# Perceiver layer with mixture of experts: the second matrix of the experts halved by output columns, with a new order ahead of the experts and at the end

### What does this kernel compute?

```python
x = x + xattn(layernorm(x), ctx, mask)          # 25088 keys, only masked blocks count
x = x + attn(layernorm(x), Wqa, Wqb, Wkva, Wkvb, Wout)   # 16 heads, causal
x = x + ffn(layernorm(x), ...)

# ffn: E = 8 experts, top 2, 40 places per expert and choice, D = 1024, F = 4096, rank 32
probs = softmax(xt @ gate_w); top_p, top_i = top_k(probs, 2)
for k in range(2):
    buf = rows of xt put into (expert, place)
    h = gelu(buf @ w1 + b1)
    y = h @ w2 + b2 + gelu(buf @ wd) @ wu
    out = out + y[expert, place] * keep * w
sh = gelu(xt @ sw1 + sb1) @ sw2 + sb2 + gelu(xt @ swd) @ swu
out = out + 0.2 * sh
```

### What does the change do?

Six things change. A half of `w2` now holds all 512 hidden rows of a step and 512 output columns, so it adds to one bank of PSUM. TensorE gets filling matmuls whose result nobody reads, around the second and third layernorm. The residual, the statistics and the normalisation ahead of the experts go tile by tile, ScalarE and VectorE convert the first halves of weights at other places in their order, and TensorE makes the positions inside the first half of the shared expert. Four memsets go to GpSimd. The shared expert's adapter is multiplied in fp32r with stacked high and low parts (98 rows) in place of float32 (33 rows), with the parts made at half 20 of the last expert. The end is done by output halves: the rows are split one half at a time, and combined in the order 0, 2, 1, 3.

```diff
             if kind == "w2":
-                return w2[bass.ds(e, 1)].rearrange("a (k x j p) d -> k x p (a j) d", x=2, j=2, p=P)[k, x]
+                return w2[bass.ds(e, 1)].rearrange("a (k j p) (x d) -> k x p (a j) d", x=2, j=4, p=P)[k, x]
...
@@ SyncE, last expert @@
+                if n == 4:
+                    for g in range(3):
+                        sp.dma_start(swub_raw[g * AR:(g + 1) * AR].rearrange("p a b -> p (a b)"), swu).then_inc(swub_in, 16)
...
@@ ScalarE @@
+                if n == 20 and isinstance(e, int) and e == E - 1:
+                    act.wait_ge(swub_in, 80)
+                    nc.scalar.activation(wub_st[:, :, :], swub_raw, ACT.Copy).then_inc(swub_hi_done, 1)
...
-            layernorm_sd(2)
-            layernorm_drain(2, 1.0, fT)
...
             act.sem_inc(gelu_done, 1)
+            act.wait_ge(wout_used, H)
             half(0, 0)
+            for t in range(NT):
+                act.wait_ge(ln_var_ready[2], t + 1)
+                nc.scalar.activation(ln_sd[:, t:t + 1], ln_var[:, t:t + 1], ACT.Sqrt).then_inc(ln_sd_ready[2], 1)
+            drain(0, 0)
+            drain(0, 1)
+            act.wait_ge(lnT_act[2], 2)
+            tokens_hi(0)
+            rows_of_tile_hi(0)
+            drain(1, 0)
+            act.wait_ge(lnT_act[2], 3)
+            act.wait_ge(lnT_dve[2], 1)
+            tokens_hi(1)
+            rows_of_tile_hi(1)
+            half(0, 1)
             act.wait_ge(gate_ps, 1)
             nc.scalar.activation(logT, ps[0:E, 4, 0:TOK], ACT.Copy).then_inc(logT_ready, 1)
-            half(0, 1)
...
-            rows_hi(E + 1)
+            act.wait_ge(comb_ps, 4 * E)
+            for a in range(2):
+                act.wait_ge(y_half, a + 1)
+                nc.scalar.activation(y_s[0][:, a, :], ps[0:SLOTS, 4 + a, :], ACT.Copy).then_inc(y_half_hi, 1)
@@ VectorE @@
+            dve.wait_ge(wout_tile, 1)
+            residual(0)
+            tile_stats(0)
+            dve.wait_ge(wout_used, H)
+            residual(1)
+            nc.vector.memset(gate_swd[:, :, E:AR], 0.0).then_inc(gate_zeroed, 1)
+            tile_normal(0)
+            tile_stats(1)
+            tile_normal(1)
...
+            tokens_lo(0)
+            dve.wait_ge(lnT_ps[2], 4)
+            nc.vector.tensor_scalar(fT[:, 4:8, P:2 * P], ps[:, 3, :].rearrange("p (c q) -> p c q", c=4), 1.0, None, ALU.mult)\
+                .then_inc(lnT_dve[2], 1)
             dve.wait_ge(b1T_ready, 1)
             half(0, 0)
+            tokens_lo(1)
...
+            rows_of_tile_lo(0)
             dve.wait_ge(log_ps, 1)
...
-            half(0, 1)
-
+            rows_of_tile_lo(1)
             dve.wait_ge(pos_ps, 1)
...
                     .then_inc(sel_ready, 1)
+            half(0, 1)
...
@@ GpSimd: memsets of ct_e, the rest of y_all, ga_st, gs_st @@
@@ TensorE @@
+            def fill(bank, count):
+
+                for _ in range(count):
+                    mm(ps[:, bank, 0:TOK], cst[:, 0:P], b1T[:, 0:TOK], start=True, stop=True)
+
             def layernorm_turn(n, hN=hN):
                 for t in range(NT):
+                    if n == 2:
+                        fill(6, 3 if t else 8)
                     pe.wait_ge(ln_h_ready[n], t + 1)
...
+                if n == 2:
+                    fill(6, 2)
...
+            fill(4, 17)
             layernorm_turn(1)
...
-                        for j in range(2):
-                            for a in range(2):
-                                mm(ps[0:SLOTS, 4 + a, :], hid_s[part][:, k % 2, 2 * x + j, :], hi[:, j, a * HALF:(a + 1) * HALF],
-                                   start=(k == 0 and x == 0 and j == 0 and part == 0), stop=False)
+                        for j in range(4):
+                            mm(ps[0:SLOTS, 4 + x, :], hid_s[part][:, k % 2, j, :], hi[:, j, :],
+                               start=(k == 0 and j == 0 and part == 0), stop=False)
...
                             if w is lo:
                                 pe.wait_ge(w_lo_done, NHALF * e + n + 1)
+                                if j == 1 and isinstance(e, int) and e == 0 and n == 0:
+                                    positions()
...
-                        pe.wait_ge(swub_in, 32)
+                        pe.wait_ge(swub_stacked, 2)
+                        pe.wait_ge(pads_set, 4)
                         for r in range(2 * NT):
-                            mm(ps[:, S_BANKS[r], :], gs[:, (r // 2) * P:(r // 2 + 1) * P], swub_sb[:, r % 2, :],
-                               start=True, stop=False)
+                            last = mm(ps[:, S_BANKS[r], :], gs_st[:, (r // 2) * P:(r // 2 + 1) * P], wub_st[:, r % 2, :],
+                                      start=True, stop=False)
+                        last.then_inc(swub_used, 1)
...
-            combine(E, range(2 * NT), S_BANKS)
+            pe.wait_ge(ct_ready, E + 1)
+            for r in (0, 2, 1, 3):
+                pe.wait_ge(y_half_ready, r % 2 + 1)
+                for part in range(2):
+                    last = mm(ps[:, S_BANKS[r], :], ct_e[:, (r // 2) * P:(r // 2 + 1) * P], y_s[part][:, r % 2, :],
+                              start=(part == 0), stop=(part == 1))
+                last.then_inc(comb_ps, 1)
```

More of the change, by code:

```diff
@@ L235, in build @@
         ga_st = sb("ga_st", [3 * AR + 2, SLOTS], F32R)
+        gs_st = sb("gs_st", [3 * AR + 2, TOK], F32R)
         late = sb("late", [P, 6480])
@@ L246, in build @@
         wub_raw = late_part(3072, [2, HALF], rows=3 * AR + 2)
-        swub_sb = late_part(4352, [2, HALF], rows=AR + 1)
+        swub_raw = late_part(4352, [2, HALF], rows=3 * AR + 2)
         ga = late_part(5376, [SLOTS], rows=AR)
@@ L292, in build @@
         wout_hi_done, wout_lo_done = sem("wout_hi_done"), sem("wout_lo_done")
-        wout_used = sem("wout_used")
+        wout_used, wout_tile = sem("wout_used"), sem("wout_tile")
+        pads_set = sem("pads_set")
         x2_ready = sem("x2_ready")
@@ L312, in build @@
         wub_hi_done, wub_stacked = sem("wub_hi_done"), sem("wub_stacked")
+        swub_hi_done, swub_stacked, swub_used = sem("swub_hi_done"), sem("swub_stacked"), sem("swub_used")
+        y_half, y_half_hi, y_half_ready = sem("y_half"), sem("y_half_hi"), sem("y_half_ready")
         hid_hi_done, hid_ready = sem("hid_hi_done"), sem("hid_ready")
@@ L338, in half_view @@
         def half_view(v, n):
-            return v.rearrange("p (c f) -> p c f", c={"w1": 8, "w2": 2, "s1": 8, "s2": 2}[HALVES[n][0]])
+            return v.rearrange("p (c f) -> p c f", c={"w1": 8, "w2": 4, "s1": 8, "s2": 2}[HALVES[n][0]])
         block = stack.enter_context(nc.Block())
@@ L382, in _ @@
             sp.dma_start(wd_sb, wd[0].rearrange("(c p) r -> p c r", p=P)).then_inc(wd_in, 16)
-            sp.dma_start(swub_sb[0:AR].rearrange("p a b -> p (a b)"), swu).then_inc(swub_in, 16)
-            sp.dma_start(swub_sb[AR:AR + 1].rearrange("p a b -> p (a b)"), sb2.rearrange("(a d) -> a d", a=1))\
-                .then_inc(swub_in, 16)
             sp.wait_ge(gate_ps, 1)
@@ L416, in _ @@
                 load(E - 1, n, E - 1, n + RAW)
-            for t in range(NT):
-                for a in range(2):
-                    sp.wait_ge(out_ready, 2 * t + a + 1)
+                if n == 4:
+                    for g in range(3):
+                        sp.dma_start(swub_raw[g * AR:(g + 1) * AR].rearrange("p a b -> p (a b)"), swu).then_inc(swub_in, 16)
+                    for g in range(2):
+                        sp.dma_start(swub_raw[3 * AR + g:3 * AR + g + 1].rearrange("p a b -> p (a b)"),
+                                     sb2.rearrange("(a d) -> a d", a=1)).then_inc(swub_in, 16)
+            for a in range(2):
+                for t in range(NT):
+                    sp.wait_ge(out_ready, 2 * a + t + 1)
                     sp.dma_start(out_v[:, t, a * HALF:(a + 1) * HALF], x_sb[:, t, a * HALF:(a + 1) * HALF])\
@@ L528, in half @@
                     expert_rows_hi(e + 1)
+                if n == 20 and isinstance(e, int) and e == E - 1:
+                    act.wait_ge(swub_in, 80)
+                    nc.scalar.activation(wub_st[:, :, :], swub_raw, ACT.Copy).then_inc(swub_hi_done, 1)
+                    act.wait_ge(gs_ready, 1)
+                    nc.scalar.activation(gs_st[0:AR, :], gs[0:AR, :], ACT.Copy).then_inc(swub_hi_done, 1)
+                    nc.scalar.activation(gs_st[2 * AR:3 * AR, :], gs[0:AR, :], ACT.Copy).then_inc(swub_hi_done, 1)
                 if n == 34:
@@ L534, in half @@
                     act.wait_ge(wub_in, 80 * e + 80)
+                    if isinstance(e, int) and e == E - 1:
+                        act.wait_ge(swub_used, 1)
                     nc.scalar.activation(wub_st[:, :, :], wub_raw, ACT.Copy).then_inc(wub_hi_done, 1)
@@ L555, in half, with drain, tokens_hi, rows_of_tile_hi @@
                         nc.scalar.activation(hid_s[0][:, k % 2, :, :], hid, ACT.Copy).then_inc(hid_hi_done, 1)
-            layernorm_sd(2)
-            layernorm_drain(2, 1.0, fT)
```

(120 more changed lines are left out.)

### What did one profiled run look like?

How to read it: one execution, slowest core, us unless ns; L and a number is a source line. 1 busy time by engine, 2 the same in 40 slices (tenths; PEclk the granted TensorE clock), 3 DMA queues, 4 the chain that set the end, 5 groups by cost and what they waited for, 6 DMA issues and landing times.

```text
span 1217.6 us, 19626 instructions
## 1 busy us (share of the span) xinstructions
PE 1167.9 (96%) x7362; PEld 931.1 (76%) x7362; DVE 931.4 (76%) x954; ACT 812.6 (67%) x1002; POOL 0.2 (0%) x4
## 2 busy tenths in 40 slices
PE   4996999996999999999999999999999999999998
PEld 3445577775988788788879887887887798889875
DVE  5113344448699879978997999799789979997994
ACT  1110243334888688958887886889588868878882
POOL 0000000000000000000000000000000000000000
PEclk9997999998999999999999999999999999999998
DMA  7505100063599989999998999899999989998980
GB/s 258 250 1 226 50 1 1 1 207 98 178 363 384 345 292 361 384 299 330 364 376 271 357 384 352 279 362 386 299 329 365 378 270 357 385 353 282 357 335 35
DMA packets 206991, 331.89 MB, mean 273 GB/s; under 512 B 15722, under 2 KB 165565, under 8 KB 206190
## 3 DMA queue, kind: packets, MB, share of 16 engines
q1 hardware_dynamic: 206958, 331.44, 78.0%
HBM read 330.36 MB, written 1.05 MB: 272 GB/s over the span
## 4 chain that ended last, share of the span: by engine, by line
PE 81%; DVE 11%; issue 4%; ACT 3%; DMA 1%; SPq 0%; DVEq 0%; ACTq 0%
PE ps L1222 15%; PE ps L1209 12%; PE ps L1214 8%; PE ps L1227 8%; PE ps L1254 7%; PE ps L1237 7%; DVE w_lo L807 6%; PE ps L1129 4%; PE ps L1023 2%; PE ps L994 2%; PE ps L1101 1%; DVE x_sb L800 1%; PE ps L1183 1%; PE ps L1069 1%; ACT w_hi L517 1%
## 5 line engine op out<-in xcount | busy, mean ns | idle before, releaser
L807 DVE TENSOR_TENSOR w_lo<-raw,w_hi 128x2048 fp32r<-128x2048 f32 x288 | 655.4, 2287 | 78.9 <-ACT w_hi L517 76.4
L517 ACT ACTIVATE w_hi<-raw 128x2048 fp32r<-128x2048 f32 x288 | 549.3, 1913 | 141.9 <-PE ps L1227 64.1
L1209 PE MATMUL ps<-xs_hl,w_hi 128*128 128x160 f32 x2048 | 321.7, 255 | 0.0
L1209 PEld LDWEIGHTS ps<-xs_hl,w_hi 128*128 128x128 f32 x2048 | 315.9, 189 | 5.3
L1214 PE MATMUL ps<-w_lo,xs_hl 128*80 128x256 f32 x1024 | 289.6, 283 | 0.6
L1214 PEld LDWEIGHTS ps<-w_lo,xs_hl 128*80 128x80 f32 x1024 | 154.7, 151 | 6.4 <-DVE w_lo L807 3.6
L1222 PE MATMUL ps<-w_hi,hid_hi 128*80 128x512 f32 x512 | 141.2, 397 | 0.0
L1222 PE MATMUL ps<-w_hi,hid_lo 128*80 128x512 f32 x512 | 139.2, 393 | 0.0
L1227 PE MATMUL ps<-w_lo,hid_hi 128*80 128x512 f32 x512 | 138.9, 393 | 0.0
L1222 PEld LDWEIGHTS ps<-w_hi,hid_lo 128*80 128x80 f32 x512 | 75.6, 148 | 43.0 <-DVE hid_lo L823 1.3
L1227 PEld LDWEIGHTS ps<-w_lo,hid_hi 128*80 128x80 f32 x512 | 75.7, 148 | 42.7
(11 more groups left out here) (233 smaller groups left out, 1276.5 us busy)
## 6 DMA issues: line engine op xcount, KB each, us to landing
raw<-in_L_ffn_w_dram SPq DMA_DIRECT2D x256, 1024.0 KB, 6.1
raw<-in_L_ffn_sw_dram SPq DMA_DIRECT2D x32, 1024.0 KB, 6.7
ring<-in_L_attn_Wout_dram SPq DMA_DIRECT2D x4, 2048.0 KB, 15.1
ring<-in_ctx_dram SPq DMA_DIRECT2D x2, 2048.0 KB, 9.3
ring<-in_L_attn_Wkvb_dram SPq DMA_DIRECT2D x1, 4096.0 KB, 24.0
ring<-in_L_attn_Wqb_dram SPq DMA_DIRECT2D x1, 3072.0 KB, 17.4
late<-in_L_ffn_wu_dram SPq DMA_DIRECT2D x24, 128.0 KB
arena<-in_L_attn_Wkva_dram SPq DMA_DIRECT2D x1, 1280.0 KB, 16.3
```

The source lines that it names most:

```text
L517: nc.scalar.activation(w_s[0][:, n % SPLIT, :], raw[:, n % RAW, :], ACT.Copy).then_inc(w_hi_done, 1)
L807: nc.vector.tensor_tensor(w_s[1][:, n % SPLIT, :], raw[:, n % RAW, :], w_s[0][:, n % SPLIT, :].bitcast(F32), ALU.subtract).then_inc(w_lo_d ...
L1209: last = mm(two_parts[:, x, j].rearrange("p h s -> p (h s)"), hi[:, c, j * P:(j + 1) * P], xs_hl[:, c].rearrange("p h s -> p (h s)"), star ...
```

### What were the times without the change?

| | |
|---|---|
| time, median of 3 runs | 1218.82 us (1218.7 to 1219.77) |
| the profiled execution: time | 1219.44 us |
| its span | 1217.6 us |
| PE busy | 1167.9 us (96%) |
| DVE busy | 931.4 us (76%) |
| ACT busy | 812.6 us (67%) |
| mean granted clock of TensorE | 0.984 of full speed |
| transfers | 331.89 MB, mean 273 GB/s |
| one stretch of 114 us in the experts (434 to 548) | PE busy 113.91, DVE 102.07, ACT 92.25 us; 341 GB/s |

### What was predicted before the run?

TensorE was taken to bind the expert loop (busy 113.9 of 114 us); savings 3.6 + 4.5 + 3.5 + 2.5 = 14.1 gave 1204.7, raised for VectorE's 1.5 us extra work to 1205.8 us, range 1201.5 to 1211.5.

### What happened to the run time?

The kernel now needs 1.2% less time.

The changed kernel takes 1204.3 us (median of 4 runs, 1203.48 to 1205.18), the kernel before 1218.76 us in the same session (1217.27 to 1219.77): ratio 0.988, 95% interval 0.9868 to 0.9892, so 14.5 us less. The forecast was 1205.8 us.

What follows compares the result with a forecast made beforehand.

Steps and rivals of the forecast that it cites:

- Second layernorm: Ahead of its turns, 17 filling matmuls bring full clock: 1.8 us from the turns and 1.8 from the first projection, 3.6.
- Routing stage: Ahead of the experts: two weight conversions (2.29 us each) moved, tile 0 started during the last projection; gather 4.5 us earlier.
- Shared adapter: In the last expert: 3.16 us of float32 matmuls become four of 0.23 us; 2.2 to 4 us saved, taken as 3.5.
- the low clock behind them may go: Behind the shared adapter's float32 matmuls: the low clock may vanish too, part of the 2.2 to 4 us.
- VectorE's extra work in the last expert: VectorE, nearly full in the last expert's rounds, gets 1.5 us more to do; forecast moved from 1204.7 to 1205.8 us.
- End: Rows split by output half hide half of the low part (1.22 us) and of the 1.02 us copy, some adding: 2.5 us.
- Expert loop: No gain or loss: twelve 512-column matmuls into one bank cost nothing more, and ScalarE's waits end on TensorE, not transfers.
- the forecast's way to a slower kernel: Expert loop: one bank costs 20 ns more per matmul, 31 us over 1536, ending near 1236 us; slower given 0.04.
- Its comparison: Loop before: 256-column matmuls, eight in a row per bank (121 ns), against 512-column on alternating banks (231); both carry some 15 ns.

### Why the prediction held in sum, and where its terms were off

The main cause of the 14.5 us is that at four places outside the six middle experts TensorE waited less, ran at full clock or needed fewer passes: 4.7 us in the routing stage ahead of the experts (5.0 up to the gather), 3.45 behind the second layernorm, 3.1 at the shared adapter in the last expert and 2.9 at the end. In the routing stage, putting VectorE's conversion of one half of weights back ahead of the selection costs 3.4 us, and taking out the filling matmuls costs 2.1 us. These two add up to more than the stage gained, so they are not shares of it.

- **Second layernorm, forecast 3.6 us:** measured 3.45. The mechanism was right: TensorE idled 8.74 us, the turns took 3.68 us at half clock and the projection 8.89; with the filling matmuls (the fills) 1.96 and 7.14. Its size is less firm than the forecast put it: in the profiled execution of the changed kernel without these fills only the turns were slow (1.7 us lost in all), since the full clock was back in the window from 106 us, before the projection. The Trainium skill, "TensorE: Matmul & The Clock Gate", section "What's actually happening", says that the same kernel can come to full speed after a different number of matmuls from run to run. The trace agrees as far as it goes: 8.89 and 7.14 us for the same 32 matmuls, in two kernels that give TensorE the same work up to there.
- **Routing stage, forecast 4.5 us:** measured 5.0 up to the gather and 4.7 up to the experts. The forecast named two conversions of 2.29 us taken out of the way and an earlier start of tile 0, and gave the fills in this stage no term. Putting back one conversion costs 3.4 us: 2.2 us later for the gather, and 1.2 more in the gather, where the granted clock fell to half behind an idle stretch of 3.15 us. That holds in the new order only. In the kernel before, the positions (each token's place at its expert, which the selection also needs) left TensorE at 298.41 us and the conversion ended at 298.85, so moving the conversion alone would have won some 0.4 us (an estimate from these two rows). The positions had to come earlier too, and they did, inside the first half of the shared expert; the granted clock there was 0.51 in the window from 292 to 294 us before, and 1.00 after. What the positions, the order by tiles and the clock are worth each was not run. Without the fills of this stage the gate's products take 5.79 us, at half clock, in place of 3.64, which accounts for their 2.1 us; they took 3.64 in the kernel before too.
- **Shared adapter, forecast 3.5 us (2.2 to 4):** 2.70 for the products and 1.68 for the shared products behind them, 4.4, and then 1.3 given back ahead of it. The 2.7 is shown: with float32 on 33 rows again the products take 3.63 us. The forecast took 3.16 us for them from a row that holds seven of their eight passes. The step that failed is "the low clock behind them may go", read as a result of these products: with the same products put back the clock stayed full, and so it did on 98 rows. The 1.68 us were lost in the profiled execution before, at a granted clock of 0.5 from 1190 to 1193 us; whether the change removed that or the next execution would not have had it stays open. That this part came out as forecast is luck as far as the runs show.
- **VectorE's extra work in the last expert, up to 1.5 us, of which the forecast's total took 1.1:** measured 1.28. TensorE waited 1.25 us for a low part, and without that work the stretch is 1.42 us shorter. So with the adapter in float32 on 33 rows the kernel is only 1.46 us longer in all, and on 98 rows 0.96: of the 2.70 us gained by fp32r half is paid back to get the parts.
- **End, forecast 2.5 us:** measured 2.9. With `w2` by rows and the rest of the new end kept, 0.84 of it is lost and 2.1 stay. The forecast counted hidden steps alone and left out the clock: in the profiled execution before, the eight combining products ran at half clock (0.56 and 0.50 from 1210 to 1214 us) and took 3.75 us; with `w2` by rows and the new end they took 2.61, with the clock at 1.00 up to 1200 us. So up to about 1.1 us of the 2.1 can be the clock (an estimate: the difference of the two), the rest the order of the combination and the smaller pieces. No run tells them apart.
- **Expert loop, "no term":** nearly. One bank in place of two cost nothing, which takes the forecast's way to a slower kernel (near 1236 us) away. Its comparison was sounder than it said: by the source all 24 matmuls of 256 columns in that row add to one bank, not eight at a time. By columns an expert is 0.14 us shorter than by rows in the otherwise same kernel, 0.84 us over six experts, and some 0.07 us shorter than in the kernel before; the forecast had zero. Why was not tried. No wait of ScalarE on a transfer appears, though the packets rose from 206991 to 239857 and the median landing of a half from 6.1 to 6.8 us (6.4 with `w2` by rows again).

So the cut by columns that names the change is worth 1.8 us of the 14.5 by the run that undoes it: 0.84 at the end, the rest a little in each expert. The forecast's total was 1.5 us too high. The shared adapter with the products behind it gave 0.9 us more than its term, the expert loop 0.45, the end 0.4 and the routing stage 0.2; the second layernorm gave 0.15 less, and VectorE's work cost 0.2 more: 1.6 us in all by the landmarks of one execution each.

### What carries over to other kernels?

Ahead of a stage bound by TensorE, list what the in-order engine does before the one result that TensorE waits for, and move weight conversions behind it. Look first at what else the result needs, and how soon behind the conversion that comes. Price such a move at the wait plus what a half clock costs afterwards. Fill a long idle stretch of TensorE with matmuls that end before its input arrives, and count only their direct worth as sure. When a cheaper product needs parts made by an engine that is already full, subtract the wait it causes: here 1.4 of 2.7 us.

### What did the runs show that was not expected?

An idle stretch of TensorE of 3.15 us was followed by 3 us at half clock in the gather (0.50 in the window 296 to 298 us), while the kernel before idled 2.19 us at the same place with the clock at 1.00 behind it. Eight float32 passes on 33 rows were followed by half clock in one kernel (0.50 at 1190 us) and by full clock in another (1.00 from 1178 to 1182 us), with the same products ahead of and behind them. In the kernel before, the clock also fell ahead of the last combining products (0.56 in the window from 1210 to 1212 us), behind an idle stretch of 2.41 us.
